# Key and value tiles in alternation, keys scaled by one column per head, and a width projection that reads dense, batch-major columns

## The chip, the core and the metric

The kernel runs on one core of a Trainium2 chip. Five engines work side by side and are ordered by semaphores alone: TensorE (PE, its weight loads are PEld), VectorE (DVE), ScalarE (ACT), GpSimd (POOL), and SyncE (SP), which here issues most of the transfers. The metric is the time of one execution on the device in microseconds. Before the change it is 1305.32 us, the median of three runs (1304.85 to 1305.49).

## The reference, cut to what matters

The program computes an encoder, two passes of a state space layer ("hydra") in a 128-wide bottleneck, paged attention with a key and value cache, and a gated feed-forward part. The changed stretch lies between the second hydra pass and the query projections:

```python
# u: output of two hydra passes, tokens x 128; xmid: their input
h = alpha * xmid + (1.0 - alpha) * h
h = xmid + h                                    # (1 + alpha) xmid + (1 - alpha) u
h = h @ w_up.T + b_up                           # the width projection, 128 -> 512
x = x + (x_cond + h)                            # x2: 1024 tokens (32 sequences of 32) x 512
k = rmsnorm(x @ Wk.T, k_norm_w)                 # 8 heads of 128; norm over each head
v = x @ Wv.T                                    # 8 heads of 128
k = rope(k, pos)                                # cos/sin tables, halves of a head exchanged
q = rope(rmsnorm(x @ Wq.T, q_norm_w), pos)      # 32 heads of 128
```

## The kernel before, in words

**Layout.** The hidden state x2T holds 512 features (4 blocks of 128 partitions) by 1024 tokens, batch-major (column 32 b + s). Inside the hydra part, u and xmid are stored the other way round (column 32 s + b), with 128 features on the partitions.

**Width projection (L1277 to L1288 on VectorE, L1663 to L1667 on TensorE, L818 on ScalarE, L598 on GpSimd).** ScalarE copies u from PSUM in two halves (L810). VectorE scales u by 1-alpha (L1278) and adds (1+alpha) xmid (L1279). TensorE makes eight f32 matmuls of 128x512 (L1666); to deliver batch-major columns it reads u through a rearranged view, in which neighbouring columns lie 32 elements apart. VectorE evicts each with bias and residual into x2T (L1287). x2T is then split into two f16 parts, high by ScalarE (x16 part 0), low by GpSimd (part 1).

**Weights.** Wk, Wv and Wq come in slots of 512 x 512 (1 MB), table `WSLOTS`: two of keys, two of values, eight of queries. SyncE loads slot n into one of two landing buffers as soon as slot n-2 is split. `split_weights(n)` makes two f16 parts of it: high by ScalarE (L744), low by VectorE (L1159).

**A tile.** A projected tile is 128 tokens by 512 columns (4 heads): twelve f16 matmuls of 128x512 (L1676; four blocks by three products of parts) into one of PSUM's banks 0 to 3. There are 16 key tiles, 16 value tiles and 64 query tiles, always eight to a weight slot. In a key tile ScalarE squares it (L823, L825; with a sum per head for two of the four heads), VectorE multiplies by the cosine and sine tables (L1295, L1298: `rotate`, results in ab) and sums the squares of the other heads (L1302), GpSimd adds the two products (L606), ScalarE takes the root of the mean square (L830), VectorE inverts it (L1306) and multiplies the whole tile, 128x512, by it (L1310, `normalise_key`). TensorE transposes the four heads (L1690, `turn_heads`) into banks 4 to 7, and the transposed tile is split in f16 parts by ScalarE (L835) and VectorE (L1315, `key_low`) into a staging buffer, from which SyncE stores four blocks of 1 MB. A value tile is only split in two f16 parts, by ScalarE (L881) and VectorE (L1335), into four buffers (vo16), each stored in one transfer of 256 KB.

**Order.** It is written out by hand for each engine: all key tiles, then all value tiles, then the queries in four turns of 16. TensorE reuses a bank of PSUM four tiles later, after VectorE has read it. TensorE's transposes of key tile n-2 stand behind the projection of key tile n; VectorE scales tile n-1 after rotating tile n.

**Beside it.** The value cache is converted to two f16 parts in 32 chunks of 256 KB, with ScalarE (high part L852, and the issue of loads and stores L842, L847) and GpSimd (low part, L601): one chunk per key tile, one for two value tiles, one for two query tiles of the first turn.

## Time and profile before

| | |
|---|---|
| median of three runs | 1305.32 us |
| the profiled execution | 1304.87 us |
| its span | 1303.1 us |
| busy: PE / DVE / ACT / POOL | 1188.1 / 895.1 / 740.6 / 664.7 us |
| width projection, first to last matmul | 214.36 to 228.5 us |
| key tiles, then value tiles (TensorE) | 228.3 to about 305, to 343.8 us |
| query tiles (TensorE) | 343.8 to 541.8 us |
| transfers, whole span | 207.55 MB, 159 GB/s on average |

Busy times are averages over stages with different limits. The stretch that the change touches is about 140 us of 1303, from 205 to 344 us; what counts is where TensorE waits inside it. In the listings a time is in us from the start of the span; a bracket behind an instruction of the timeline gives how long its engine had been idle, and what released it.

### The profile page before, as it was taken

Reading aid. Unit: us, or ns where it says so; the run is one execution under the profiler, and the core shown is the slowest. Engines: PE = TensorE matmul, PEld = TensorE weight load, DVE = VectorE, ACT = ScalarE, POOL = GpSimd, SP = SyncE. Lnnn points to the kernel's source line nnn. Section 1 sums busy time; section 2 is a strip of 40 time slices with the busy share of each in tenths; the row PEclk is TensorE's granted clock in tenths of the full one; section 3 lists DMA queues with packets and bytes.
Section 4 is the critical chain, followed back from the end, with each engine's and each line's share of the span. In section 5 each row is a group of like instructions: output and inputs, shape, how many; then the busy total and the mean of one; then the engine's idle time right before and its main releaser. Section 6 shows DMA issues by size and latency. Waiting matters only on the chain.

```text
span 1303.1 us, 32853 instructions
## 1 busy us (share of the span) xinstructions
PE 1188.1 (91%) x9497; PEld 772.8 (59%) x9497; DVE 895.1 (69%) x1925; ACT 740.6 (57%) x1691; POOL 664.7 (51%) x1104
## 2 busy tenths in 40 slices
PE   0779897779999999889999999999999998999994
PEld 0544644334455555378888888888888884444442
DVE  4836584785587888778888888888888875332335
ACT  1225553554566775477777777777777774231223
POOL 3711002663367885577777777777777750000020
PEclk9968998989999999889999999999999999999996
DMA  6300000439757763577777777777777788844001
GB/s 140 122 0 1 1 0 33 151 115 300 258 176 224 211 217 94 150 193 211 213 210 210 209 209 210 210 209 209 210 210 211 210 227 246 245 128 132 1 1 66
DMA packets 152926, 207.55 MB, mean 159 GB/s; under 512 B 16545, under 2 KB 106913, under 8 KB 152610
## 3 DMA queue, kind: packets, MB, share of 16 engines
q1 hardware_dynamic: 133746, 180.86, 49.8%
q10 hardware_dynamic: 19120, 25.96, 6.1%
q8 instruction: 29, 0.48, 0.2%
q14 instruction: 31, 0.25, 0.1%
HBM read 154.33 MB, written 52.43 MB: 159 GB/s over the span
## 4 chain that ended last, share of the span: by engine, by line
PE 79%; DVE 7%; issue 4%; ACT 3%; POOL 2%; ACTq 2%; DMA 1%; POOLq 0%; SPq 0%; DVEq 0%
PE psum L1757 13%; PE psum L1786 13%; PE psum L1836 13%; PE psum L1676 12%; PE psum L1771 9%; PE psum L1789 2%; PE psum L1534 2%; PE psum L1690 2%; PE psum L1769 2%; DMA vn_s<-vo 1%; PE psum L1579 1%; PE psum L1666 1%; PE psum L1759 1%; PE psum L1553 1%; DVE condT L1152 1%
## 5 line engine op out<-in xcount | busy, mean ns | idle before, releaser
L1676 PE MATMUL psum<-w,x 128*128 128x512 f16 x1152 | 265.5, 383 | 2.1 <-DVE vo L1335 2.1
L1378 DVE CUSTOM_DVE_ANT_0 prob<-psum,mask,nrow 128x544 f32<-128x544 f32 x256 | 199.5, 779 | 88.1 <-PE psum L1759 85.8
L653 POOL TENSOR_SCALAR prob<-prob,ri 128x544 f32<-128x544 f32 x256 | 184.3, 720 | 109.1 <-DVE ri L1385 99.9
L1757 PE MATMUL psum<-kring,q 128*128 128x512 f16 x768 | 224.5, 383 | 3.5 <-DVE mx L1378 2.0
L962 ACT ACTIVATE phi<-psum 128x512 f16<-128x512 f32 (+1 forms) x256 | 165.9, 649 | 106.5 <-PE psum L1771 106.5
L1786 PE MATMUL psum<-phi,vring 128*128 128x128 f16 x2048 | 206.7, 219 | 1.7 <-DVE plo L1391 1.7
L1391 DVE TENSOR_TENSOR plo<-psum,phi 128x512 f16<-128x512 f32 (+1 forms) x256 | 193.8, 758 | 14.6 <-ACT phi L962 6.4
L954 ACT ACTIVATE prob<-prob,mx 128x544 f32<-128x544 f32 x256 | 191.6, 749 | 6.8
L618 POOL COPY kring<-KT 128x256 f32 x512 | 188.3, 399 | 14.1 <-issue 6.6
L1676 PEld LDWEIGHTS psum<-w,x 128*128 128x128 f16 x1152 | 113.6, 99 | 125.1 <-issue 5.8
L1786 PE MATMUL psum<-plo,vring 128*128 128x128 f16 x1024 | 184.7, 219 | 0.0
L1836 PE MATMUL psum<-wo,o 128*128 128x512 f16 x768 | 166.9, 379 | 2.7 <-DVE o L1443 2.7
L1786 PEld LDWEIGHTS psum<-phi,vring 128*128 128x128 f16 x2048 | 168.1, 98 | 1.9 <-ACT phi L962 1.9
L1771 PE MATMUL psum<-pkb,prob 128*128 128x128 f32 x1024 | 158.8, 278 | 4.0 <-POOL prob L653 4.0
L1759 PE MATMUL psum<-kring,q 128*128 128x32 f16 x768 | 137.6, 179 | 0.0
L1836 PEld LDWEIGHTS psum<-wo,o 128*128 128x128 f16 x768 | 75.1, 98 | 91.9 <-issue 2.9
L1771 PEld LDWEIGHTS psum<-pkb,prob 128*128 128x128 f32 x1024 | 114.4, 142 | 19.5 <-POOL prob L653 4.5
L1757 PEld LDWEIGHTS psum<-kring,q 128*128 128x128 f16 x768 | 75.5, 98 | 68.2 <-issue 6.3
L623 POOL TENSOR_TENSOR ab<-ab 128x512 f32<-128x512 f32 x64 | 81.2, 1269 | 55.0 <-DVE ab L1298 53.9
L698 POOL TENSOR_TENSOR x2T<-x2T,hT 128x4096 f32<-128x4096 f32 x1 | 9.3, 9323 | 181.2 <-DVE hT L1455 181.2
L1786 PEld LDWEIGHTS psum<-plo,vring 128*128 128x128 f16 x1024 | 100.2, 98 | 1.4
L1295 DVE TENSOR_TENSOR ab<-psum,tabs 128x512 f32<-128x512 f32 x80 | 55.0, 687 | 44.2 <-ACT stage L825 35.5
(279 smaller groups left out, 1957.2 us busy)
## 6 DMA issues: line engine op xcount, KB each, us to landing
vring<-vc_s SPq DMA_DIRECT2D x512, 128.0 KB, 3.0
q_s<-stage SPq DMA_DIRECT2D x16, 1024.0 KB, 5.6
o_s<-oring SPq DMA_DIRECT2D x32, 512.0 KB, 2.6
q<-q_s SPq DMA_DIRECT2D x31, 512.0 KB, 3.2
oland<-o_s SPq DMA_DIRECT2D x8, 1792.0 KB, 12.1
KT<-in_vc ACTq DMA_DIRECT2D x32, 256.0 KB, 2.9
vc_s<-KT ACTq DMA_DIRECT2D x32, 256.0 KB, 3.3
wland<-in_wqT SPq DMA_DIRECT2D x8, 1024.0 KB, 10.0
```

Of the source, the lines that this page charges most:

```text
L618: pool.tensor_copy(kring[:, par, n, :], KT[:, ds(page * (HK * S), HK * S)]).then_inc(s_kc, 1)
L653: pool.tensor_scalar(prob[:, slot, :], prob[:, slot, :], ri[:, slot:slot + 1], PSCALE, ALU.mult, ALU.mult).then_inc(s_pn, 1)
L954: act.activation(prob[:, slot, :], prob[:, slot, :], ACT.Exp, bias=mx[:, slot:slot + 1], scale=-1.0, accum_out=rs[:, slot:slot + 1]).then_ ...
L962: act.activation(phi[:, half, LC * u:LC * u + LC + P * u], turned(u), ACT.Copy).then_inc(s_ph, 1)
L1378: dve.tensor_tensor_reduce(out=prob[:, slot, :], in0=score(k), in1=mask[:, k // 8 % 2, :], scale=nrow[:, k // 8 % 2, group(k):group(k) + 1 ...
L1391: dve.tensor_tensor(plo[:, half, at], turned(u), phi[:, half, at], ALU.subtract).then_inc(s_pl, 1)
L1676: mm = pe.matmul(out, lhsT=lhsT, rhs=rhs, start=(k == 0 and a + b == 0), stop=(k == KC - 1 and a == 1))
L1757: pe.matmul(s[:, 0:LC].rearrange("p (a c) -> p a c", c=S), lhsT=q, rhs=kring16[:, par, 0:NPP, l, S * g:S * g + S], start=m == 0, stop=m == 2)
L1759: mm = pe.matmul(s[:, LC:LK], lhsT=q, rhs=kring16[:, par, NPP, l, S * g:S * g + S], start=m == 0, stop=m == 2)
L1771: mm = pe.transpose(bank(4 + u)[:, P * c:P * c + P], prob[:, slot, P * c:P * c + P], G("ident"))
L1786: pe.matmul(o, lhsT=vring[:, par, c, l, D * g:D * g + D], rhs=part[:, half, at], start=(c == 0 and l == 0 and part is phi), stop=False)
L1836: mm = pe.matmul(bank(m), lhsT=o16[:, par, a, r, P * m:P * m + P], rhs=wo16[:, par, b, r, :], start=first and par + r + n == 0, stop=last ...
```

## The change

Three things are rearranged.

1. Tiles. `KV_ORDER` is the new order on TensorE, VectorE, ScalarE and GpSimd: two key tiles, then value and key tiles in turn (k0 k1 v0 k2 v1 k3 ... v5 k7), v6 v7 k8 k9, again in turn (v8 k10 ... v13 k15), v14 v15. Key and value weights alternate in the slots, so that the first value weights are needed at the third tile. Splits of weights, cache chunks and the stores of keys move to other tiles; the value tiles' f16 buffers move into the lower part of KT. The two first key stores, for which ScalarE waits ahead of the query tiles, are issued after the store of value tile 13, the other two after the last value tile.
2. Scaling of keys. One VectorE instruction of 128x512 with a broadcast operand becomes four of 128x128, each with one column as its scalar.
3. Width projection. ScalarE's copy of u carries the factor (1 in the first hydra pass, 1-alpha in the second). VectorE writes (1+alpha) xmid + u in two halves into a new buffer ub (a free part of cacc), batch-major, before it splits the first weights. TensorE reads ub densely, after both halves.

```diff
-WSLOTS = [("wkT", n) for n in range(2)] + [("wvT", n) for n in range(2)] + [("wqT", n) for n in range(HK)]
+WSLOTS = [(name, n) for n in range(2) for name in ("wkT", "wvT")] + [("wqT", n) for n in range(HK)]
+KV_ORDER = [("k", 0), ("k", 1)] + [t for n in range(6) for t in (("v", n), ("k", n + 2))] + \
+    [("v", 6), ("v", 7), ("k", 8), ("k", 9)] + [t for n in range(8, 14) for t in (("v", n), ("k", n + 2))] + [("v", 14), ("v", 15)]
+K_AT = [KV_ORDER.index(("k", n)) for n in range(KTILES)]
+V_AT = [KV_ORDER.index(("v", n)) for n in range(VTILES)]
...
+        ub = cacc[:, 2, :]
...
-        vo16 = [vo[:, n, :].bitcast(F16).rearrange("p (l n) -> p l n", l=2) for n in range(4)]
+        vo16 = [KT[:, WCOLS * n:WCOLS * n + WCOLS].bitcast(F16).rearrange("p (l n) -> p l n", l=2) for n in range(4)]
...
+                if n in (8, 10):
+                    load_weights(4 + (n - 8) // 2)
+                if n == 13:
+                    store_keys(0)
+            store_keys(1)
...
+            chunk = 0
+            for kind, n in KV_ORDER:
+                if kind == "k":
+                    pool.wait_ge(s_ab, n + 1)
+                    pool.tensor_tensor(ab[:, n % 4, 0, :], ab[:, n % 4, 0, :], ab[:, n % 4, 1, :], ALU.add).then_inc(s_add, 1)
+                if kind == "k" or n % 2 == 0:
+                    cache_low(chunk)
+                    chunk += 1
...
+                after(act, s_pj, [0, 0, K_AT[7] + 1, V_AT[7] + 1, K_AT[15] + 1][n] if n < 5 else WTILES * (n - 1))
...
-                    act.activation(u[:, HALF * h:HALF * h + HALF], bank(2 + h), ACT.Copy).then_inc(s_u, 1)
+                    act.sem_inc(s_seen, 1)
+                    act.activation(u[:, HALF * h:HALF * h + HALF], bank(2 + h), ACT.Copy, scale=alpha[:, ds(i + 2, 1)]).then_inc(s_u, 1)
...
+            def value_high(n):
+                act.wait_ge(s_pj, V_AT[n] + 1)
+                if n >= 4:
+                    act.wait_ge(s_vst[n % 4], 16 * (n // 4))
+                act.activation(vo16[n % 4][:, 0], bank(V_AT[n] % 4), ACT.Copy, scale=1 / WSCALE).then_inc(s_vh, 1)
+
+            chunk = 0
+            for kind, n in KV_ORDER:
+                if kind == "k":
+                    act.wait_ge(s_pj, K_AT[n] + 1)
+                    if n >= 2:
+                        act.wait_ge(s_red, n - 1)
+                    squares(ksq[n % 2], K_AT[n], kms[:, n, :])
+                    if n >= 1:
+                        key_rms(n - 1)
+                    if n >= 2:
+                        key_high(n - 2)
+                    if n == 0:
+                        split_weights(1, 1)
+                    elif n == 15:
+                        split_weights(4, 0)
+                else:
+                    value_high(n)
+                    if n == 14:
+                        key_rms(KTILES - 1)
+                    elif n == 6:
+                        split_weights(2, 0)
+                    elif n == 7:
+                        split_weights(3, 1)
+                if kind == "k" or n % 2 == 0:
+                    cache_high(chunk)
+                    chunk += 1
             for n in range(KTILES - 2, KTILES):
                 key_high(n)
-            act.wait_ge(s_red, KTILES)
-            for n in range(VTILES):
-                act.wait_ge(s_pj, KTILES + n + 1)
-                if n >= 4:
-                    act.wait_ge(s_vst[n % 4], 16 * (n // 4))
-                act.activation(vo16[n % 4][:, 0], bank(n % 4), ACT.Copy, scale=1 / WSCALE).then_inc(s_vh, 1)
-                if n % WTILES == 1:
-                    split_weights(3 + n // WTILES, 3 + n // WTILES)
-                if n % 2 == 0:
-                    cache_high(KTILES + n // 2)
+            split_weights(5, 1)
...
+            for h in range(2):
+                sl = slice(HALF * h, HALF * h + HALF)
+                dve.wait_ge(s_u, 5 + h)
+                dve.scalar_tensor_tensor(out=ub.rearrange("p (b s) -> p s b", s=S)[:, 16 * h:16 * h + 16, :],
+                                         in0=xmid[:, sl].rearrange("p (s b) -> p s b", b=B), scalar=alpha[:, 1:2],
+                                         in1=u[:, sl].rearrange("p (s b) -> p s b", b=B), op0=ALU.mult, op1=ALU.add).then_inc(s_ub, 1)
             split_weights(0, 0)
-
-            dve.wait_ge(s_u, 6)
-            prep(dve.tensor_scalar(u[:, :], u[:, :], alpha[:, 2:3], None, ALU.mult))
-            dve.scalar_tensor_tensor(out=u[:, :], in0=xmid[:, :], scalar=alpha[:, 1:2], in1=u[:, :],
-                                     op0=ALU.mult, op1=ALU.add).then_inc(s_u, 1)
...
-                x = heads(ab[:, n % 4, 0, :])
-                dve.tensor_tensor(x, x, bc(kms[:, n, :], 2, [P, REP, D]), ALU.mult).then_inc(s_kn, 1)
+                for r in range(REP):
+                    x = ab[:, n % 4, 0, D * r:D * r + D]
+                    dve.tensor_scalar(x, x, kms[:, n, r:r + 1], None, ALU.mult).then_inc(s_kn, 1)
...
+            def value_low(n):
+                dve.wait_ge(s_vh, n + 1)
+                dve.scalar_tensor_tensor(out=vo16[n % 4][:, 1], in0=bank(V_AT[n] % 4), scalar=1 / WSCALE,
+                                         in1=vo16[n % 4][:, 0], op0=ALU.mult, op1=ALU.subtract).then_inc(s_ve, 1)
+
+            for kind, n in KV_ORDER:
+                if kind == "k":
                     dve.wait_ge(s_sq, 3 * n + 3)
                     if n >= 4:
                         dve.wait_ge(s_turn, n - 3)
-                    rotate(n, 2)
+                    rotate(n, K_AT[n], 2)
                     sum_squares(ksq[n % 2], kms[:, n, :])
-                    if n % WTILES == 1:
-                        split_weights(n // WTILES + 1, n // WTILES + 1)
-                if 1 <= n <= KTILES:
-                    normalise_key(n - 1)
-                if n >= 2:
-                    key_low(n - 2)
-
-            for n in range(VTILES):
-                dve.wait_ge(s_vh, n + 1)
-                dve.scalar_tensor_tensor(out=vo16[n % 4][:, 1], in0=bank(n % 4), scalar=1 / WSCALE,
-                                         in1=vo16[n % 4][:, 0], op0=ALU.mult, op1=ALU.subtract).then_inc(s_ve, 1)
-                if n % WTILES == 1:
-                    split_weights(3 + n // WTILES, 3 + n // WTILES)
+                    if n == 0:
+                        split_weights(1, 1)
+                    if n >= 1:
+                        normalise_key(n - 1)
+                    if n >= 2:
+                        key_low(n - 2)
+                    if n == 15:
+                        split_weights(4, 0)
+                else:
+                    value_low(n)
+                    if n == 14:
+                        normalise_key(KTILES - 1)
+                    elif n == 6:
+                        split_weights(2, 0)
+                    elif n == 7:
+                        split_weights(3, 1)
+            for n in range(KTILES - 2, KTILES):
+                key_low(n)
+            split_weights(5, 1)
...
-                          rhs=u[:, :].rearrange("p (s b) -> p b s", b=B)[:, 16 * h:16 * h + 16, :],
+                          rhs=ub[:, HALF * h:HALF * h + HALF],
...
+            def bank_read(at):
+
+                kind, n = KV_ORDER[at]
+                pe.wait_ge(s_ab if kind == "k" else s_ve, n + 1)
+
+            for at, (kind, n) in enumerate(KV_ORDER):
+                slot = 2 * (n // WTILES) + (kind == "v")
                 if n % WTILES == 0:
-                    next_weights(n // WTILES)
-                if n in (0, 4):
+                    next_weights(slot)
+                if kind == "k" and n in (0, 4):
                     pe.wait_ge(s_xl, n + KC)
-                if n >= 4:
-                    pe.wait_ge(s_ab, n - 3)
-                projected(n // WTILES, n)
-                if n >= 2:
-                    turn_heads(n - 2, n - 2, s_kn)
-
-            for n in range(VTILES):
-                m = n % TILES
-                if n % WTILES == 0:
-                    next_weights(2 + n // WTILES)
-                if n < 4:
-                    pe.wait_ge(s_ab, KTILES - 3 + n)
-                else:
-                    pe.wait_ge(s_ve, n - 3)
-                projected(n // WTILES, n)
-                if n < 2:
-                    turn_heads(KTILES - 2 + n, KTILES - 2 + n, s_kn)
-
-            pe.wait_ge(s_ve, VTILES)
+                if at >= 4:
+                    bank_read(at - 4)
+                projected(slot % 2, n, at)
+                if kind == "k" and n >= 2:
+                    turn_heads(n - 2, n - 2, s_kn, REP)
+                elif kind == "v" and n >= 14:
+                    turn_heads(n, n, s_kn, REP)
+            for at in range(KTILES + VTILES - 4, KTILES + VTILES):
+                bank_read(at)
```

Not shown: `turn_heads` waits for four signals a key tile, `projected` and `rotate` take the bank from the place in the order, the rotation tables signal another semaphore and VectorE waits for them at once, and alpha has a fourth column.

VectorE between the hydra loop and the key tiles, before (`u`, and after `cacc`, is the operand of the width projection, `w` the f16 weights):

```order
L1159 SCALAR_TENSOR_TENSOR w<-wland,w 128x2048 [waits s_wh]
L1278 TENSOR_SCALAR u<-u,alpha 128x1024 [waits s_u]
L1279 SCALAR_TENSOR_TENSOR u<-xmid,alpha,u 128x1024 [waits s_prep]
L1287 SCALAR_TENSOR_TENSOR x2T<-psum,pka,x2T 128x512 [waits s_xc,s_up]
L1287 SCALAR_TENSOR_TENSOR x2T<-psum,pka,x2T 128x512 [waits s_up] x7
L1295 TENSOR_TENSOR ab<-psum,tabs 128x512 [waits s_sq,s_tab]
L1298 TENSOR_TENSOR ab<-psum,tabs 128x4x64 x2
L1302 TENSOR_REDUCE kms<-vo 128x2
```

and after:

```order
L1304 SCALAR_TENSOR_TENSOR cacc<-xmid,alpha,u 128x16x32 [waits s_u] x2
L1185 SCALAR_TENSOR_TENSOR w<-wland,w 128x2048 [waits s_wh]
L1314 SCALAR_TENSOR_TENSOR x2T<-psum,pka,x2T 128x512 [waits s_xc,s_up]
L1314 SCALAR_TENSOR_TENSOR x2T<-psum,pka,x2T 128x512 [waits s_up] x7
L1322 TENSOR_TENSOR ab<-psum,tabs 128x512 [waits s_sq]
L1325 TENSOR_TENSOR ab<-psum,tabs 128x4x64 x2
L1329 TENSOR_REDUCE kms<-vo 128x2
L1185 SCALAR_TENSOR_TENSOR w<-wland,w 128x2048 [waits s_wh]
```

The weight split stood ahead of the passes over u and now stands behind the writing of ub; the second weight split now stands behind the first key tile.

VectorE around one key tile in the steady part, before:

```order
L1295 TENSOR_TENSOR ab<-psum,tabs 128x512 [waits s_turn,s_sq]
L1298 TENSOR_TENSOR ab<-psum,tabs 128x4x64 x2
L1302 TENSOR_REDUCE kms<-vo 128x2
L1306 RECIPROCAL kms<-kms 128x4 [waits s_kr1]
L1310 TENSOR_TENSOR ab<-ab,kms 128x512 [waits s_add,s_kr2]
L1315 TENSOR_TENSOR stage<-psum,stage 128x4x128 [waits s_eh]
```

and after, for a key tile and a value tile (`KT` is where the value tile's parts now lie):

```order
L1322 TENSOR_TENSOR ab<-psum,tabs 128x512 [waits s_turn,s_sq]
L1325 TENSOR_TENSOR ab<-psum,tabs 128x4x64 x2
L1329 TENSOR_REDUCE kms<-vo 128x2
L1333 RECIPROCAL kms<-kms 128x4 [waits s_kr1]
L1338 TENSOR_SCALAR ab<-ab,kms 128x128 [waits s_add,s_kr2]
L1338 TENSOR_SCALAR ab<-ab,kms 128x128 x3
L1343 TENSOR_TENSOR stage<-psum,stage 128x4x128 [waits s_eh]
L1348 SCALAR_TENSOR_TENSOR KT<-psum,KT 128x512 [waits s_vh]
```

The scaling has become four instructions, and a value tile's low part stands behind each key tile.

TensorE from the width projection to the fourth projected tile, before:

```order
L1666 MATMUL psum<-u,pka 128x512 [waits s_u]
L1666 MATMUL psum<-u,pka 128x512 x7
L1676 MATMUL psum<-w,x 128x512 [waits s_xl,s_wl,s_wh]
L1676 MATMUL psum<-w,x 128x512 x35
L1690 MATMUL psum<-pkb,ab 128x128 [waits s_kn]
L1690 MATMUL psum<-pkb,ab 128x128 x3
L1676 MATMUL psum<-w,x 128x512 x12
L1690 MATMUL psum<-pkb,ab 128x128 [waits s_kn]
L1690 MATMUL psum<-pkb,ab 128x128 x3
```

and after:

```order
L1704 MATMUL psum<-cacc,pka 128x512 [waits s_ub]
L1704 MATMUL psum<-cacc,pka 128x512 x7
L1714 MATMUL psum<-w,x 128x512 [waits s_xl,s_wl,s_wh]
L1714 MATMUL psum<-w,x 128x512 x23
L1714 MATMUL psum<-w,x 128x512 [waits s_wl,s_wh]
L1714 MATMUL psum<-w,x 128x512 x23
L1728 MATMUL psum<-pkb,ab 128x128 [waits s_kn]
L1728 MATMUL psum<-pkb,ab 128x128 x3
L1714 MATMUL psum<-w,x 128x512 [waits s_ab]
L1714 MATMUL psum<-w,x 128x512 x11
```

Before, three key tiles stand in a row on one weight slot; now the wait for the second slot stands behind two key tiles, and a value and a key tile stand ahead of the first transposes.

## Rows read from the trace of the kernel before

**Rows 1.** The page's chain that ended last, share of the span by engine.

```profile
PE 79%; DVE 7%; issue 4%; ACT 3%; POOL 2%; ACTq 2%; DMA 1%; POOLq 0%; SPq 0%; DVEq 0%
```

**Rows 2.** The chain in order of time: start us, us, what (records).

```profile
126.11 6.12 PE psum L1579 x14
...
214.36 14.12 PE psum L1666 x16
...
313.94 9.79 DMA vn_s<-vo
...
332.56 8.61 DMA vn_s<-vo
343.82 7.94 PE psum L1676 x36
...
411.40 2.59 PE psum L1676 x12
414.43 2.59 PE psum L1676 x12
```

**Rows 3.** Stretches: us, busy (instructions) of PE, PEld, DVE, ACT, POOL, clock, DMA share, GB/s.

```profile
221.00:228.00 7.00, 7.00 (x9) 1.56 (x8) 3.00 (x4) 2.64 (x5) 4.64 (x4) 1.00 0.01 2
...
256.00:300.00 44.00, 35.38 (x162) 16.83 (x161) 39.81 (x73) 23.56 (x81) 29.69 (x21) 0.92 0.43 140
...
306.00:324.00 18.00, 17.67 (x83) 7.84 (x82) 6.79 (x8) 6.70 (x11) 4.57 (x3) 1.00 1.00 329
```

**Rows 4.** Timeline of one key tile: start us, us, engine, line, operation [idle before].

```profile
259.53 0.41 DVE L1302 TENSOR_REDUCE kms<-vo 128x2 f32<-128x256 f32 x1
259.69 1.26 POOL L606 TENSOR_TENSOR ab<-ab 128x512 f32<-128x512 f32 x1 [0.93 <-DVE ab L1298]
...
260.06 1.45 DVE L1310 TENSOR_TENSOR ab<-ab,kms 128x512 f32<-128x512 f32 x1
260.92 1.60 POOL L601 TENSOR_TENSOR KT<-KT 128x512 f16<-128x512 f32 x1
...
261.43 0.68 DVE L1315 TENSOR_TENSOR stage<-psum,stage 128x512 f16<-128x512 f32 x1
...
263.29 0.41 DVE L1302 TENSOR_REDUCE kms<-vo 128x2 f32<-128x256 f32 x1
```

**Rows 5.** Timeline from the last u to the first key tiles, VectorE, ScalarE, GpSimd.

```profile
207.61 0.60 ACT L810 ACTIVATE u<-psum 128x512 f32<-128x512 f32 x1 [0.41 <-PE psum L1660]
208.10 1.90 ACT L744 ACTIVATE w<-wland 128x2048 f16<-128x2048 f32 x1
210.03 2.29 DVE L1159 SCALAR_TENSOR_TENSOR w<-wland,w 128x2048 f16<-128x2048 f32 x1 [3.17 <-ACT w L744]
...
216.48 0.75 DVE L1287 SCALAR_TENSOR_TENSOR x2T<-psum,pka,x2T 128x512 f32<-128x512 f32 x1 [2.17 <-PE psum L1666]
...
217.26 0.63 ACT L818 ACTIVATE x<-x2T 128x512 f16<-128x512 f32 x1 [7.26 <-DVE x2T L1287]
217.97 1.16 POOL L598 TENSOR_TENSOR x<-x2T,x 128x512 f16<-128x512 f32 x1 [108.75 <-ACT x L818]
...
236.62 2.86 DVE L1159 SCALAR_TENSOR_TENSOR w<-wland,w 128x2048 f16<-128x2048 f32 x1 [0.30 <-ACT w L744]
```

**Rows 6.** Matmuls of two lines: ns min/median/max, first and last start.

```profile
L1666 PE MATMUL psum<-u,pka x16: 1035/1038/1222, 214.4 to 227.4; 128*128 128x512 f32 x16
...
L1579 PE MATMUL psum<-xpad,tapw x56: 589/592/612, 115.5 to 181.3; 128*128 128x512 f32 x56
```

**Rows 7.** VectorE instructions of two lines: ns min/median/max, first and last start.

```profile
L1140 DVE TENSOR_SCALAR whi<-wgat,cmask x32: 271/282/1307, 29.8 to 81.9; 64x128 f16<-64x128 f32 x32
...
L1310 DVE TENSOR_TENSOR ab<-ab,kms x16: 846/1448/1453, 239.6 to 302.3; 128x512 f32<-128x512 f32 x16
```

**Rows 8.** ScalarE by line and form: busy us, mean ns | idle before.

```profile
L724 ACT ACTIVATE hbuf<-psum,bias 128x512 f32<-128x512 f32 x16 | 10.9, 687 | 25.0 <-PE psum L1546 24.9
...
L727 ACT ACTIVATE xmid<-psum,pka 128x512 f32 x2 | 2.2, 1122 | 30.1 <-PE psum L1553 30.1
```

70 lines of the change are left out of this document (24 added, 46 removed).

## The prediction

> **What bounds the kernel now.** The page's chain of waits comes first: TensorE carries 79% of it [rows 1], so what counts is where TensorE waits. The same chain in order of time shows where the changed stretch begins and ends [rows 2]: the width projection starts at 214.36 us and ends at 228.5, where the key projections begin; the first query tile starts at 343.82. From there a query tile costs TensorE 3.03 us (414.43 minus 411.40), 2.59 for its twelve projection matmuls and 0.44 for its transposes. Without any wait, 32 key and value tiles would cost 32 x 2.59 + 16 x 0.44 = 90 us; they take 115.3. So 25 us are waits.
>
> The table by stretches says of what kind [rows 3]. In the key stretch (256 to 300) VectorE is busy 39.8 of 44 us at a transfer share of 0.43; in the value stretch (306 to 324) VectorE is busy 6.8 of 18 and the transfer engines are full (1.00, 329 GB/s). The timeline of a key tile shows VectorE going round in 3.76 us (263.29 minus 259.53, reduction to reduction), of which the scaling by the norm, L1310, is 1.37 from start to next start (261.43 minus 260.06) [rows 4]. In the value stretch the chain runs over two stores of value tiles, 9.79 and 8.61 us [rows 2]. One half is bound by VectorE, the other by transfers, and alternating tiles lays one beside the other.
>
> **The front.** ScalarE delivers the second half of u at 208.21 (the first 1.0 earlier) and its part of the weight split at 210.0; VectorE splits from 210.03 to 212.32, then makes two passes over u, and TensorE starts at 214.36 [rows 2, 5]. The eight width matmuls take 14.12 us, two records each of 1038 ns, also from 221 to 228 where the granted clock is 1.00 [rows 2, 3, 6]. The convolution's matmuls have the same shape, but read the elements of a row one behind the other: 592 ns a record, seven in 6.12 us, 0.874 each [rows 2, 6]. I take the strided reading as the cause and 8 x 0.874 = 7.0 us after.
>
> The factor 1-alpha moves into ScalarE's copy of u, which is made anyway with a scale: nothing. VectorE writes ub in two halves, from 207.3 and from 208.4 on. No row has a VectorE write with steps of 128 bytes. Below, a pass of this size with two operands is 0.68 (L1315 [rows 4]); above, ScalarE's strided xmid write takes 1122 against 687 ns for its dense twin, 1.63 times [rows 8], which makes 1.12. I take 1.12, as it is the only row with such steps: ready at 209.5, TensorE starts at 209.6 and is through at 216.6. The split still waits for ScalarE until 210.03 and ends at 212.32; only then VectorE evicts the first projection, so a slower ub is hidden by the split and the pass over u that is gone. Evictions take 0.75, then ScalarE 0.63 and GpSimd 1.16 a tile [rows 5]. GpSimd is the slowest of the three, so the fourth low half, for which key tile 0 waits, comes at 212.35 + 0.75 + 0.63 + 4 x 1.2 = 218.6. Key tile 0 starts at 218.7 instead of 228.5: **9.8 us earlier**.
>
> A rule of the Trainium skill speaks against this part ("SBUF — State Buffer", section "Door 1: The DMA port swizzle"): the buffer is served in lines of 16 bytes, and an access that goes to a new line pays. By it the penalty is moved to VectorE's write and not removed; the 1.63 times of rows 8 agrees in kind. By it the front comes out as above, as long as the weight split ends after ub.
>
> **The start of the joint stage.** Two tiles in, TensorE needs the first value weights. Key tile 0 ends at 221.3; ScalarE squares it (an estimate of 0.9) and splits (1.90), to 224.2; VectorE's part takes 2.29 with GpSimd idle and 2.86 with GpSimd at work [rows 5], here the latter. Value tile 0 starts at 227.2 where TensorE is free at 223.9: 3.3 us of wait.
>
> **The steady pair.** TensorE: 2.59 + 3.03 = 5.62 us for a value and a key tile. VectorE: 3.76 - 1.37 for a key tile without its scaling, 0.62 for a value tile (like L1315 with overlap), and four one-column scalings. Undisturbed one takes 0.28 (median of L1140, half the partitions, same columns); while GpSimd worked, L1140 reached 1.31 [rows 7]. Bounds for the four: 1.1 and 5.2. I go by the nearest row and the order of events: L1310 itself takes 1448 beside GpSimd and 846 alone [rows 7]. GpSimd's addition starts at 259.69 and ends at 260.95, 0.9 after a scaling would begin; a cache half follows it at 260.92 [rows 4] and takes about 1.2 undisturbed. So the first scaling waits for the addition (1.0), the second for the cache half (1.1), and the last two find GpSimd idle, whose next addition waits for VectorE: 2.2 to 2.7. I take 2.2; VectorE then needs 3.76 - 1.37 + 2.2 + 0.62 = 5.2 a pair, under 5.62. A scaled tile is there 5.0 after the next key tile's projection and TensorE asks for it at 5.2: hidden, by little. ScalarE (23.6 of 44 us in the key stretch, so 2.0 a key tile, and 0.6 + 0.3 for a value tile and half a cache chunk) and GpSimd (29.7 of 44, so 2.5, and 0.8) stay under it [rows 3]. Value stores leave one per 5.6 us with three pairs, 17 us, until their buffer is needed, against a store of 9.79 at full engines: those waits go.
>
> The Trainium skill has the collision as a rule ("SBUF — State Buffer", section "Who interferes with whom"): VectorE in a two-port mode and GpSimd exclude each other for a whole instruction, and the first to issue holds the ports. The 1307 ns of rows 7 agrees. With a GpSimd instruction ahead of each of the four, this rule gives rival A.
>
> **The joins.** Six pairs from 227.2 end at 260.9, value tile 6 at 263.5. The third weight split is queued behind it: 0.7 + 1.9 + 2.3, so key tile 8 starts at 268.5 where TensorE is free at 266.1 (2.4 of wait). Key tiles 8 and 9 are neighbours, so the transposes of tile 7 stand before it is scaled: 1.5 more, value tile 8 at 276.0. Six pairs: 309.7. Then value tile 14, whose transposes wait 2.2 for the scaling of key tile 14; value tile 15; the transposes of key tile 15, on VectorE behind a split and a value tile, about 2; the last bank is read at 319.7. **The queries start at 319.7 instead of 343.8, 24.1 us earlier**, and nothing behind is changed.
>
> One cost there is bounded only. Ahead of the first query tile ScalarE waits for two key stores of 1 MB, issued after value tile 13, near 306. At 329 GB/s [rows 3] they take 6.4 us, with other transfers in the way about 12: 318. ScalarE is at its fifth split until about 321. From 0 to 10 us; I take none.
>
> **Sum.** The profiled execution took 1304.87 us (span 1303.1): 1304.9 - 24.1 = 1280.8, forecast **1281**. The median of the runs, 1305.32, is 0.45 above it.
>
> **Rivals.**
> A: every scaling waits for GpSimd. At 1.31 each VectorE needs 3.01 + 5.2 = 8.2 a pair against 5.62; over 14 pairs 36 us, more than the 24 gained: 1317, slower. It decides from (24.1/14 + 5.62 - 3.01)/4 = 1.08 us a scaling. For it: the 1307 ns. Against: GpSimd has 3.3 us of work a pair, and its next addition waits for VectorE. 5%.
> A', the milder form: 3.3 for the four, 6.3 a pair, 0.7 x 14 = 10 us: 1291. 10%.
> B: the strided reading is not what makes the width matmuls slow. Then they take 14.1 from 209.6, key tile 0 starts at 223.7: 5 lost, 1286. Against it stands the full clock beside 1038 ns. 5%.
> C: transfers crowd at the end. Four key stores, three value stores, a weight tile and five cache chunks are 8 MB around 308 to 333, 320 GB/s, as dense as the old value stretch. If ScalarE waits for them 10 us: 1291. Against: TensorE's four banks are a lead. 8%.
>
> **How the numbers follow.** 72% for the forecast, by itself 1276 (the last waits of the joins vanish, 5 us) to 1288. With A', B and C the range is 1274 to 1294; A is left out. 0.2%, 2.6 us, is about what a measurement of this kernel can tell from no change. Faster 0.94 (all but A and a tail of A' and C together), same 0.02, slower 0.04.
>
> **What would show it.** Width matmuls at 592 ns a record; key tile 0 at 218 to 219; a pair in 5.6 to 5.8 us; the one-column scalings at a mean of 0.5 to 0.6 us; no wait on value stores; the first query tile at 318 to 322 and all behind it shifted as a block. Wrong if a pair takes over 6.3 us, if the scalings' mean is above 1 us, or if ScalarE stands on a key store when the queries begin.

## The result, and the profile after

The kernel after takes 1293.24 us (median of 4 runs, 1291.98 to 1299.46) beside 1305.40 (4 runs, 1304.85 to 1305.81) for the kernel before: ratio 0.9916, 95% interval 0.9888 to 0.9943. It is 12.2 us faster; the forecast was 24. The time lies inside the forecast's range, 1274 to 1294, but near the end that only the rivals A' and C had opened; the forecast by itself ended at 1288.

The profiled execution took 1299.46 us (span 1297.7), 6.2 above the median. The page of the kernel after, its span and the chain that ended last:

```profile
span 1297.7 us, 32908 instructions
...
PE 82%; DVE 7%; issue 4%; ACT 3%; POOL 2%; ACTq 1%; POOLq 0%; DVEq 0%
```

TensorE's share of the chain rose from 79% [rows 1] to 82%, and the DMA share is gone from it. Two marks cut the difference into pieces: the last transposes of u (the `utok` wait, ahead of the width projection) and the first query tile (a group of 36 matmuls). In the timeline of the kernel before, the first mark and the first key tile:

```profile
206.92 0.66 PE L1660 MATMUL psum<-pkb,utok 128*128 128x128 f32 x4 [0.35 <-DVE utok L1272]
...
228.31 7.95 PE L1676 MATMUL psum<-w,x 128*128 128x512 f16 x36
```

Between the marks the kernel before takes 136.9 us (206.92 to 343.82, the latter in [rows 2]), the kernel after 124.0 (212.07 to 336.05): **12.9 us** gained. Ahead of the first mark the profiled execution is 5.15 us late and behind the second one 2.37; 12.9 - 5.15 - 2.37 = 5.4 is the difference of the spans. Nothing shows that the 5.15 are the change's: of eight other traces of kernels with the same code up to this point (below), three have the mark at 205.5 to 208.5 us and five at 211.2 to 212.1. What decides between the two isn't known. So the marks measure the change, and a single span doesn't.

The front, in the timeline of the kernel after (start us, us, engine, line, operation, idle before and who ended it):

```profile
212.07 0.66 PE L1698 MATMUL psum<-pkb,utok 128*128 128x128 f32 x4 [0.35 <-DVE utok L1298]
212.67 2.04 DVE L1304 SCALAR_TENSOR_TENSOR cacc<-xmid,alpha,u 128x512 f32<-128x512 f32 x2 [0.65 <-ACT u L823]
...
214.76 7.13 PE L1704 MATMUL psum<-cacc,pka 128*128 128x512 f32 x16 [2.02 <-DVE cacc L1304]
...
223.73 5.34 PE L1714 MATMUL psum<-w,x 128*128 128x512 f16 x24 [1.84 <-POOL x L608]
```

The sixteen records of the width projection take 7.13 us instead of 14.12 [rows 2, 6]; the first key tile starts 11.66 us behind the mark instead of 21.39 (206.92 to 228.31). Of these 9.7 us, 4.7 are gained ahead of the first width matmul (2.69 us behind the mark instead of 7.44) and 5.0 from there to the key tile.

TensorE in the joint stage, same view (L1714 projects a tile in 12 records, L1728 transposes):

```profile
232.44 7.03 PE L1714 MATMUL psum<-w,x 128*128 128x512 f16 x24 [3.37 <-DVE w L1185]
239.31 0.60 PE L1728 MATMUL psum<-pkb,ab 128*128 128x128 f32 x4
...
244.92 0.60 PE L1728 MATMUL psum<-pkb,ab 128*128 128x128 f32 x4
...
251.32 0.65 PE L1728 MATMUL psum<-pkb,ab 128*128 128x128 f32 x4 [0.61 <-DVE ab L1338]
...
269.05 0.60 PE L1728 MATMUL psum<-pkb,ab 128*128 128x128 f32 x4
...
278.68 5.28 PE L1714 MATMUL psum<-w,x 128*128 128x512 f16 x12 [3.84 <-issue]
...
289.26 0.66 PE L1728 MATMUL psum<-pkb,ab 128*128 128x128 f32 x4 [1.87 <-DVE ab L1338]
...
324.83 0.60 PE L1728 MATMUL psum<-pkb,ab 128*128 128x128 f32 x4
...
330.29 0.66 PE L1728 MATMUL psum<-pkb,ab 128*128 128x128 f32 x4 [2.27 <-DVE ab L1338]
...
335.14 0.66 PE L1728 MATMUL psum<-pkb,ab 128*128 128x128 f32 x4 [1.60 <-DVE ab L1338]
336.05 7.93 PE L1714 MATMUL psum<-w,x 128*128 128x512 f16 x36 [0.25 <-issue]
```

A pair (a value tile and a key tile) takes 5.6 us (239.31 to 244.92), the next 6.4 (244.92 to 251.32); of the eleven pairs four take 6.4, the others 5.6 to 5.8. Two groups are slow by themselves: the 24 records at 232.44 take 7.03 instead of 5.34, the 12 at 278.68 take 5.28 instead of 2.75. Both stand behind a wait of over 3 us, and the table by stretches has the granted clock there (columns as in [rows 3]):

```profile
232.00:236.00 4.00, 3.56 (x11) 1.43 (x12) 3.96 (x8) 0.00 (x0) 3.67 (x3) 0.68 0.62 194
...
279.00:284.00 5.00, 5.00 (x14) 1.94 (x13) 2.37 (x2) 0.01 (x1) 0.00 (x0) 0.50 0.15 52
```

0.50 is the lower level, 1.2 GHz: key tile 8 ran wholly at it. What makes some pairs long is in the timeline of VectorE and GpSimd over two key tiles:

```profile
247.49 1.27 POOL L618 TENSOR_TENSOR ab<-ab 128x512 f32<-128x512 f32 x1 [3.24 <-DVE ab L1325]
...
247.85 3.41 DVE L1338 TENSOR_SCALAR ab<-ab,kms 128x128 f32<-128x128 f32 x4
248.71 2.27 POOL L611 TENSOR_TENSOR KT<-KT 128x512 f16<-128x512 f32 x2
...
253.80 1.27 POOL L618 TENSOR_TENSOR ab<-ab 128x512 f32<-128x512 f32 x1 [2.81 <-DVE ab L1325]
...
254.17 2.48 DVE L1338 TENSOR_SCALAR ab<-ab,kms 128x128 f32<-128x128 f32 x4
255.02 1.15 POOL L611 TENSOR_TENSOR KT<-KT 128x512 f16<-128x512 f32 x1
```

Four scalings take 2.48 us where one cache half of GpSimd follows its addition, and 3.41 where two do. Five of the sixteen key tiles have 3.4. Those of the second tile, one by one (ns min/median/max, first and last start), and over the whole stage (busy us, mean ns):

```profile
L1338 DVE TENSOR_SCALAR ab<-ab,kms x4: 273/626/1191, 254.2 to 256.4; 128x128 f32<-128x128 f32 x4
```

```profile
L1338 DVE TENSOR_SCALAR ab<-ab,kms 128x128 f32<-128x128 f32 x64 | 42.8, 728 | 0.6
```

The shortest takes 273 ns, one that meets a GpSimd instruction up to 1191. The mean is 728 ns. At the last key tile, where no GpSimd instruction is left beside them, the four take 0.88 us together:

```profile
334.21 0.88 DVE L1338 TENSOR_SCALAR ab<-ab,kms 128x128 f32<-128x128 f32 x4
```

That is as much as the one broadcast instruction takes undisturbed (0.846 us, [rows 7]). By themselves the four cost nothing; what they cost, they cost beside GpSimd.

### The profile page after: what moved, and what is told of

It is laid out like the page before. It is cut to its first block, busy times and chain, and to the rows that moved or that the text cites. A ratio compares the mean times of both kernels' runs of the same rounds, so it can differ in the third digit from the quotient of the medians.

```text
span 1297.7 us, 32908 instructions
## 1 busy us (share of the span) xinstructions
PE 1183.9 (91%) x9497; PEld 774.6 (60%) x9497; DVE 915.9 (71%) x1974; ACT 740.1 (57%) x1691; POOL 653.8 (50%) x1104
## 4 chain that ended last, share of the span: by engine, by line
PE 82%; DVE 7%; issue 4%; ACT 3%; POOL 2%; ACTq 1%; POOLq 0%; DVEq 0%
PE psum L1714 15%; PE psum L1792 13%; PE psum L1821 13%; PE psum L1871 13%; PE psum L1806 9%; PE psum L1728 2%; PE psum L1824 2%; PE psum L1572 2%; PE psum L1804 2%; PE psum L1617 1%; DVE ab L1338 1%; PE psum L1591 1%; PE psum L1794 1%; PE psum L1895 1%; DVE condT L1178 1%
## 5 line engine op out<-in xcount | busy, mean ns | idle before, releaser
L1714 PE MATMUL psum<-w,x 128*128 128x512 f16 x1152 | 265.9, 383 | 9.3 <-issue 4.1
L1714 PEld LDWEIGHTS psum<-w,x 128*128 128x128 f16 x1152 | 113.4, 99 | 132.1 <-issue 15.9
L635 POOL TENSOR_TENSOR ab<-ab 128x512 f32<-128x512 f32 x64 | 81.2, 1269 | 59.5 <-DVE ab L1325 58.5
## 6 DMA issues: line engine op xcount, KB each, us to landing
vring<-vc_s SPq DMA_DIRECT2D x512, 128.0 KB, 3.1
```

Of the source, the lines that this page charges most:

```text
L1714: mm = pe.matmul(out, lhsT=lhsT, rhs=rhs, start=(k == 0 and a + b == 0), stop=(k == KC - 1 and a == 1))
```

## The experiments

Ten more measurements were made, two of them repeats, in three groups (e1 to e4, e5 to e8, e9 and e10), each beside its own runs of the kernel before (medians 1308.21, 1306.17 and 1307.95 us), and the ratios are to these. "Stretch" is the time between the two marks, in one trace of each kernel.

| Kernel | us (median) | Ratio, 95% interval | Stretch us | Pairs | Wait, then key tile 8 |
|---|---|---|---|---|---|
| before | | 1 | 136.9 | | |
| after | 1293.24 | 0.9916, 0.9888 to 0.9943 | 124.0 | 5.6 / 6.4 | 3.84, 5.28 |
| after, again (e8_again) | 1296.16 | 0.9917, 0.9896 to 0.9939 | 124.0 | 5.6 / 6.4 | 3.84, 5.28 |
| front alone (e1_front) | 1297.90 | 0.9910, 0.9875 to 0.9944 | 128.0 | | |
| four scalings alone (e2_scale) | 1323.39 | 1.0107, 1.0073 to 1.0141 | 153.0 | | |
| after, one scaling (e3_one) | 1285.02 | 0.9807, 0.9763 to 0.9851 | 114.1 | 5.6 | 2.27, 4.25 |
| after, matmuls in the waits (e4_fill) | 1293.87 | 0.9876, 0.9841 to 0.9912 | 121.3 | 5.6 / 6.4 | 0.87, 2.75 |
| after, small second cache half (e5_small) | 1294.15 | 0.9904, 0.9875 to 0.9932 | 119.7 | 5.6 | 3.14, 4.04 |
| one scaling, third split early (e6_early) | 1286.02 | 0.9860, 0.9827 to 0.9893 | 116.8 | 5.6 | 0.31, 2.75 |
| one scaling, second and third early (e7_best) | 1282.39 | 0.9816, 0.9793 to 0.9839 | 113.2 | 5.6, the first 6.4 | 0.30, 2.75 |
| the same again (e10_both) | 1286.85 | 0.9845, 0.9817 to 0.9872 | 113.4 | 5.6, the first 6.5 | 0.30, 2.75 |
| one scaling, second early (e9_second) | 1282.92 | 0.9804, 0.9777 to 0.9831 | 111.8 | 5.6, the first 6.4 | 2.27, 4.44 |

**The parts by themselves.** The kernel before with the third part alone, the front:

```diff
-            split_weights(0, 0)
-            dve.wait_ge(s_u, 6)
-            prep(dve.tensor_scalar(u[:, :], u[:, :], alpha[:, 2:3], None, ALU.mult))
...
+            for h in range(2):
+                dve.wait_ge(s_u, 5 + h)
+                dve.scalar_tensor_tensor(out=ub.rearrange("p (b s) -> p s b", s=S)[:, 16 * h:16 * h + 16, :], ...
+            split_weights(0, 0)
```

> The kernel before with part 3 alone (ub written batch-major in halves ahead of the weight split, ScalarE's scaled copy, dense reads by TensorE); tiles and scaling as before. My theory: the front was forecast rightly, and in the profiled execution of the changed kernel the first key tile comes 11.8 us after ScalarE's last-but-one u copy begins instead of 21.7: so 9.9 us of gain by itself, about 1295.4 us, width matmuls 592 ns a record, the key and value stretch unchanged at 115 us. Rival: the front's gain is eaten by the transfer-bound value stretch, whose stores and cache chunks then start earlier but take the same engines: about 1300, with the first query tile only 5 us earlier.

It takes 1297.9 us, 10 less than the runs of before beside it. From the mark to the first key tile it is 11.7 us (207.95 to 219.62) instead of 21.4: 9.7 gained, the whole of the front. The stage behind it takes 116.3 against 115.5. So the front stands by itself and is neither helped nor spoiled by the new order. By time the front alone (0.9910) can't be told from the whole change (0.9916); only the stretch shows what the other two parts add, 4.0 us.

```profile
210.63 8.83 PE L1672 MATMUL psum<-cacc,pka 128*128 128x512 f32 x16 [2.02 <-DVE cacc L1284]
219.62 7.93 PE L1682 MATMUL psum<-w,x 128*128 128x512 f16 x36 [0.16 <-POOL x L600]
```

Here the sixteen records of the width projection took 8.83 us, 1.7 more than in the kernel after, as they did in two more traces below (in one of these the granted clock was 0.50 from 213 to 215 us), and the first key tile came no later: it waits for GpSimd's low halves of x2T, and not for the last width matmul.

The kernel before with the second part alone, the scaling:

```diff
-                dve.tensor_tensor(x, x, bc(kms[:, n, :], 2, [P, REP, D]), ALU.mult).then_inc(s_kn, 1)
+                for r in range(REP):
+                    x = ab[:, n % 4, 0, D * r:D * r + D]
+                    dve.tensor_scalar(x, x, kms[:, n, r:r + 1], None, ALU.mult).then_inc(s_kn, 1)
```

> The kernel before with part 2 alone (four one-column scalings a key tile instead of one broadcast instruction). Theory: each scaling that meets a GpSimd instruction waits for its end; in the all-key stretch there are GpSimd's addition and one cache half a tile, so four take 2.4 us instead of 1.37 and the key tile goes from 3.76 to 4.8 us; over 14 tiles that is 14 us slower, about 1319. Rival (the scalings themselves are cheap and the alternation is what lets GpSimd pile up): 0.28 each, 3.5 us a tile, about 1302.

It is slower than before by 1.1%, 4 us more than expected, and its stretch is 16 us longer. In its timeline:

```profile
249.63 2.48 DVE L1311 TENSOR_SCALAR ab<-ab,kms 128x128 f32<-128x128 f32 x4
250.48 1.15 POOL L601 TENSOR_TENSOR KT<-KT 128x512 f16<-128x512 f32 x1
...
252.16 1.11 PE L1691 MATMUL psum<-pkb,ab 128*128 128x128 f32 x4 [2.28 <-DVE ab L1311]
...
253.07 4.00 PE L1677 MATMUL psum<-w,x 128*128 128x512 f16 x12
```

Here no value tile lies between, and yet the four take 2.48 us against 1.37 for the one they replace [rows 4]: 1.1 more a key tile. In a stage where VectorE sets the pace TensorE pays that in full, and at every second tile again in clock: behind a wait of 2.28 us the transposes take 1.11 instead of 0.60, and the next tile 4.00 instead of 2.75. VectorE goes round in 4.8 us, as expected, and in 5.4 where it waits 0.54 for the squares of such a slow tile.

**The order without the four scalings.** The kernel after with the one broadcast instruction put back (the diff above, reversed):

> The changed kernel with one broadcast scaling of 128x512 a key tile instead of four. Theory: every second pair no longer takes 6.4 us but 5.62 (six pairs, 4.9 us), the third weight split starts about 1 us earlier, so 5 to 8 us faster than the changed kernel, 1285 to 1288. Rival (the 6.4 us pairs come from transfers or ScalarE, not from the scalings): no difference, 1292 to 1293, pairs still alternate 5.6 and 6.4.

1285.0 us, the median of three runs (1282.55 to 1289.42; a fourth, 5175.6, is left out), ratio 0.9807 with the widest interval of all. TensorE in its timeline:

```profile
232.25 5.34 PE L1713 MATMUL psum<-w,x 128*128 128x512 f16 x24 [3.37 <-DVE w L1185]
237.43 0.60 PE L1727 MATMUL psum<-pkb,ab 128*128 128x128 f32 x4
...
265.52 0.60 PE L1727 MATMUL psum<-pkb,ab 128*128 128x128 f32 x4
...
273.56 4.25 PE L1713 MATMUL psum<-w,x 128*128 128x512 f16 x12 [2.27 <-issue]
...
282.08 0.66 PE L1727 MATMUL psum<-pkb,ab 128*128 128x128 f32 x4 [1.06 <-DVE ab L1337]
...
315.84 0.61 PE L1727 MATMUL psum<-pkb,ab 128*128 128x128 f32 x4
...
325.94 7.93 PE L1713 MATMUL psum<-w,x 128*128 128x512 f16 x36 [0.28 <-issue]
```

and VectorE's groups of the joint stage (222 to 336), then the scaling beside GpSimd:

```profile
L1337 DVE TENSOR_TENSOR ab<-ab,kms 128x512 f32<-128x512 f32 x16 | 22.6, 1410 | 0.5
```

```profile
245.62 1.26 POOL L618 TENSOR_TENSOR ab<-ab 128x512 f32<-128x512 f32 x1 [2.79 <-DVE ab L1325]
...
245.98 1.45 DVE L1337 TENSOR_TENSOR ab<-ab,kms 128x512 f32<-128x512 f32 x1
246.84 2.72 POOL L611 TENSOR_TENSOR KT<-KT 128x512 f16<-128x512 f32 x2
```

Every pair takes 5.6 to 5.7 us, and the stretch falls from 124.0 to 114.1. The sixteen scalings cost VectorE 22.6 us where the sixty-four cost 42.8. One long instruction waits once, for the addition, and then holds what it shares with GpSimd: the cache halves behind it wait, and they can afford to (2.72 for two instead of 2.27). Four short ones give way to each GpSimd instruction that comes in between. The rule that the prediction weighed, from the Trainium skill ("SBUF — State Buffer", section "Who interferes with whom"), says that of GpSimd and VectorE in a two-port mode whoever issues first holds the shared ports for a whole instruction; the 273 and 1191 ns above agree with it.

**Is it the second cache half?** The kernel after, with GpSimd's cache half behind a value tile cut to 16 of its 512 columns from the fourth chunk on (so most of these low halves isn't computed):

```diff
-                    cache_low(chunk)
+                    cache_low(chunk, 512 if kind == "k" or chunk < 3 else 16)
```

> The changed kernel (four scalings) in which GpSimd's low part of the cache chunks at value tiles, from the fourth chunk on, is computed over 16 columns instead of 512 (the rest of these low parts is left out). Theory: in every second pair the third scaling waits for the second cache half; with it almost gone the four take 2.4 us in every pair, pairs are 5.62 without exception, 5 us faster than the changed kernel, as far as this cause goes: 1287 to 1289. Rival (the alternation of 5.6 and 6.4 comes from something else at even value tiles, such as ScalarE's cache copy or its transfers): pairs stay as they are.

The four scalings stay four:

```profile
247.13 2.49 DVE L1338 TENSOR_SCALAR ab<-ab,kms 128x128 f32<-128x128 f32 x4
247.98 1.33 POOL L611 TENSOR_TENSOR KT<-KT 128x512 f16<-128x512 f32 x2
```

They now take 2.5 us at each key tile but the last, none takes 3.41, and every pair is 5.6 to 5.8 us long. So the 6.4 us pairs come from the second cache half. The stretch falls by 4.3 us, to 119.7. The time doesn't show it: 1294.15 instead of the 1287 to 1289 expected, 2.0 us less than the kernel after on the same chip, with overlapping intervals of the two ratios.

**Is it the clock?** The kernel after, with 12 and 14 matmuls that nobody reads, ahead of the waits for the second weight split (value tile 0) and the third (key tile 8):

```diff
+FILL = {("v", 0): 12, ("k", 8): 14}
...
+                if (kind, n) in FILL:
+                    for k in range(FILL[kind, n]):
+                        pe.matmul(bank(at % 4), lhsT=x16[:, 0, k % 4, 0:P], rhs=x16[:, 0, k % 4, 0:HALF], start=True, stop=True)
```

> The changed kernel with 12 and 14 extra f16 matmuls of 128x512 into the free bank, placed ahead of TensorE's waits for weights at value tile 0 and key tile 8, so that TensorE is not idle there (26 extra matmuls whose result is overwritten). Theory: after these waits the clock of TensorE is granted at half for a while (key tile 8 took 5.07 us instead of 2.59, the first value and key tile 6.87 instead of 5.2): without idle time the tiles behind run at full clock, 3 to 5 us faster than the changed kernel, 1288 to 1290. Rival (the slow tiles are slow for their operands, or the extra matmuls cost what they give): 1292 or later.

```profile
276.89 2.75 PE L1715 MATMUL psum<-w,x 128*128 128x512 f16 x12 [0.87 <-DVE w L1186]
...
284.95 1.12 PE L1729 MATMUL psum<-pkb,ab 128*128 128x128 f32 x4 [2.28 <-DVE ab L1339]
285.86 6.60 PE L1715 MATMUL psum<-w,x 128*128 128x512 f16 x24
```

With TensorE at work through the wait, key tile 8 takes 2.75 us instead of 5.28. But the clock then falls one wait later, at the transposes of tile 7 (1.12 instead of 0.66, and the 24 records behind them 6.60 instead of 5.34), so of 2.5 us won 0.9 are left (267.22 to 292.30 = 25.08, against 269.05 to 295.03 = 25.98). The first value tile ran at full clock too, 1.8 more, though the kernel with one scaling shows that without extra matmuls. The stretch is 121.3, 2.7 less; by time the kernel isn't to be told from the one after, and the 1288 to 1290 expected didn't come. That key tile 8 is slow for the clock and not for its operands is shown; filling the waits gains little, as the next wait takes the clock down.

**Moving the splits.** Now with one scaling, for the joins. The third split (key tiles 8 to 11) behind key tile 7 instead of value tile 6:

```diff
                     squares(ksq[n % 2], K_AT[n], kms[:, n, :])
+                    if n == 7:
+                        split_weights(2, 0)
...
-                    elif n == 6:
-                        split_weights(2, 0)
```

> One broadcast scaling, and the third weight split moved from value tile 6 to key tile 7 on ScalarE and VectorE, where its old weights have just been used for the last time. Theory: the wait of 2.3 us ahead of key tile 8 goes and with it the half clock behind it (key tile 8 took 4.1 us there instead of 2.6): 3.5 to 4 us faster than with one broadcast scaling alone, 1280 to 1283. Rival (VectorE, which then does the split ahead of the scaling of key tile 6, makes TensorE wait for that scaling instead): no gain.

The wait at key tile 8 falls to 0.31 us, but the transposes of key tile 7 then wait 4.12 instead of 1.06, and the 24 records after them take 7.03 instead of 5.34. The stretch is 116.8, and the rival of the expectation is what came; 1.7 of that is the half clock at the first value tile, which this execution had and the kernel with one scaling had not, so 115.1 against 114.1. VectorE still has both splits ahead of the scaling of tile 7, so it is done with it no earlier: 59.6 us behind the first key tile, 57.9 without the 1.7, against 58.5. The wait was moved, not removed. Its time, 1286.0, is no different from 1285.0 either, and outside the 1280 to 1283 expected.

The second split moved as well, right behind the first:

```diff
             split_weights(0, 0)
+            split_weights(1, 1)
```

> As the one before, and the second weight split done right behind the first on ScalarE and behind the evictions of the width projection on VectorE, both of which are idle there for 3 to 4.5 us. Theory: value tile 0 no longer waits 3.4 us, and no half clock behind it: 3 to 5 us faster than the one before, 1276 to 1279, and faster than the changed kernel by 14 to 16. Rival: ScalarE's f16 copies of the hidden state, behind the second split, start later and hold the first key tile back by as much.

> The changed kernel once more, unaltered, beside the others on one chip: its time varied between 1292.0 and 1299.5 where the stretch that the change touches took the same. Theory: what varies is the granted clock in the hydra part ahead of it and the output projection behind it, which every version shares: 1291 to 1300 again, median about 1293, while the kernel before scatters as well (1304.2 to 1312.6). Rival: the changed kernel scatters more than the one before because of its own waits.

TensorE in the timeline of the kernel with both splits moved:

```profile
220.18 10.52 PE L1712 MATMUL psum<-w,x 128*128 128x512 f16 x48 [0.16 <-POOL x L608]
...
275.49 1.12 PE L1726 MATMUL psum<-pkb,ab 128*128 128x128 f32 x4 [4.12 <-DVE ab L1338]
276.39 7.28 PE L1712 MATMUL psum<-w,x 128*128 128x512 f16 x24
```

Four tiles run as one block of 48 records: the wait of 3.37 us ahead of the first value tile is gone, and the half clock behind it; but the first pair takes 6.4 us, with a wait of 0.67 for VectorE's scaling. 1282.39 us, above the 1276 to 1279 expected, and 13.8 less than the kernel after beside it (1296.16), with intervals of the ratios that don't touch. The stretches differ by 10.8; where the other 3 us lie isn't shown. The kernel after, repeated, came out at 1294.15 to 1296.72, 3 us above the median expected and with less scatter than the kernel before beside it (1302.29 to 1310.77); it has the ratio of its first measurement to 0.0001 and every wait of the stretch to 0.1 us.

> The kernel after with one broadcast scaling and with only the second weight split moved forward, right behind the first one; the third stays behind value tile 6. Theory (each wait of TensorE costs its own length and then a stretch at half clock, and a split moved ahead of a join only moves the wait from key tile 8 to the transposes of key tile 7): the first value tile starts without a wait as in the kernel with both splits moved, the wait at key tile 8 is back (2.3 us, then 4.1 instead of 2.6 us for the tile), but that at the transposes shrinks from 4.1 to about 1.1; from the first width matmul to the first query tile 107 to 110.5 us against 110.5 with both moved, and the time is 0 to 3 us less than e10's. Rival (the third split moved is what gains): the stretch is 113 us or more and the time 2 to 4 us above e10's.

> The kernel with one scaling and both the second and the third weight split moved forward, once more, beside the one that moves only the second. 1280 to 1284 us, the stretch from the first width matmul to the first query tile 110 to 111 us, the transposes of key tile 7 waiting 4.1 us for VectorE. If the gain over the kernel after is no more than a difference between executions, it comes out at 1287 or above.

The second split moved and the third left where it was: the stretch is 111.8, the shortest, and 1.4 to 1.6 us below that with both moved (113.2, 113.4). From the first width matmul to the first query tile it is 109.1, inside the 107 to 110.5 expected. In its trace the wait at key tile 8 is back at 2.27 and the tile takes 4.44; the transposes of tile 7 wait 1.24. By time it is 3.9 us below its neighbour (1282.92 against 1286.85), 0.9 more than expected, and the intervals overlap (0.9777 to 0.9831, 0.9817 to 0.9872). The rival, that the third split moved is what gains (a stretch of 113 or more), is refuted: moved alone it gave nothing, and left out it gave the shortest stretch. The repeated kernel came out 4.5 us above its first measurement and above the 1280 to 1284 expected, 0.15 under the 1287 that was to speak for a mere difference between executions, with the same stretch: medians of different groups differ by that much. What holds over both groups is that these kernels are 1.3% to 2.2% faster than before and faster than the kernel after.

## Why the prediction was wrong by half

**The front was right.** Forecast 9.8 us; 9.7 in the profile after and 9.7 with the front alone. The steps came out: records of 7.13/16 = 446 ns on average start to start (the forecast 0.874 a matmul, measured 0.89), ub in 2.04 us for the two halves (forecast 2 x 1.12), the first key tile 11.66 us behind the mark. Rival B, that strided reading is not what makes the width matmuls slow, is refuted: the same matmuls, reading as many bytes densely, take half the time, both at a granted clock of 1.00 ([rows 3], and 1.00 from 214 to 222 us in the kernel after). And key tile 0 waits for GpSimd, as forecast.

**The start of the stage was right, its clock was not priced.** The first value tile waits 3.37 us (forecast 3.3). Behind it 24 records took 1.7 us longer, at a granted clock of 0.68. This is not tied to the four scalings: behind the same wait of 3.37 the kernel with one scaling kept its clock (5.34 us for 24), and e5_small, e6_early and e8_again didn't. The loss could have been read ahead of the result: in the kernel before, behind a wait of 3.78 us, a tile takes 5.28 instead of 2.75.

```profile
276.11 1.11 PE L1690 MATMUL psum<-pkb,ab 128*128 128x128 f32 x4 [3.78 <-DVE ab L1310]
277.01 5.28 PE L1676 MATMUL psum<-w,x 128*128 128x512 f16 x12
```

**The steady pair: this step failed.** The prediction took 2.2 us for four scalings, "the last two find GpSimd idle", and so had them hidden in every pair. That is the order of events where one cache half stands in the queue, and the trace has 2.48 there. Behind each even value tile GpSimd has the value tile's cache half in its queue right behind the key tile's, and the third scaling meets it: 3.41, a pair of 6.4 us. The code shown ahead of the prediction has it (`if kind == "k" or n % 2 == 0`); the prediction counted GpSimd's work a pair and not its place. This is rival A' (3.3 for the four, 6.3 a pair), at four pairs of eleven and not at all of its 14, so it cost less there than its 10 us. In the two runs of pairs it cost 1.65 us (239.31 to 269.05 = 29.74, against 28.09 from 237.43 to 265.52 with one scaling) and 1.81 (289.26 to 324.83 = 35.57, against 33.76).

**The joins: right in kind, too small.** Forecast 2.4 us ahead of key tile 8; measured 3.84, and the tile at half clock another 2.5, which stood in the sum as nothing. With one scaling it is 2.27 and 1.5. The three waits behind it are near their forecast: 1.87 for 1.5, 2.27 for 2.2, 1.60 for about 2. VectorE comes to the join later, as it had little slack before it and has more scalings there, and its split then stands behind a cache half of GpSimd, 2.98 us instead of 2.29:

```profile
275.27 1.15 POOL L611 TENSOR_TENSOR KT<-KT 128x512 f16<-128x512 f32 x1 [1.27 <-ACT KT L865]
275.60 2.98 DVE L1185 SCALAR_TENSOR_TENSOR w<-wland,w 128x2048 f16<-128x2048 f32 x1
```

With this cache half cut (e5_small) the split takes 2.28 and the wait is 3.14, 0.70 less: the same collision. Against the kernel with one scaling this join cost 1.59 us up to the start of key tile 8 and 2.06 from there to the transposes of tile 7, the last waits (2.27 and 1.60) 1.12.

The account of the stretch, the kernel after against that with one scaling: 1.7 clock at the first value tile, 1.65 + 1.81 pairs, 1.59 + 2.06 + 1.12 joins = 9.9, which is 124.0 - 114.1. All but the first come with the four scalings, 8.2 us: 3.5 in the pairs and 4.8 in the joins. The expectation of the kernel with one scaling had 4.9 for the pairs.

**The forecast was one of another kernel.** It had the first query tile 101.0 us behind the first key tile. The kernel after takes 112.3 (223.73 to 336.05), that with one scaling 102.4 (223.54 to 325.94). The alternation does what the prediction said of it, to 1.4 us, about what the clock costs at key tile 8 (4.25 instead of 2.75); what it was to gain went back into the scalings. By parts, from the stretches: front 8.9 alone (9.7 at its own end), order 114.1 instead of 128.0, so 13.9, four scalings minus 9.9; the sum is 12.9.

In the prediction's own terms the 112.3 - 101.0 = 11.3 us too many are: 3.5 in the pairs, where the four scalings were to be hidden; 4.7 of clock, which wasn't priced, 1.7 at the first value tile and 3.0 at key tile 8 and the transposes behind it; 1.4 for the longer wait at key tile 8; 1.7 in small differences, about half of them behind value tile 14. So two terms failed, the scalings' place in the pair and the clock behind the waits; and with one scaling the waits are short enough that all but 1.4 us of the 11.3 go, part of it by luck, as the clock held at the first value tile.

**What was right besides.** No value store is waited for, and they land in a median of 3.7 us. Rival C, key stores at the end, cost nothing: the first query tile waits 0.25. Rival A (1.31 each) didn't come: the mean is 728 ns, between the 0.5 to 0.6 that were to show the forecast right and the 1 us that was to show it wrong. "Wrong if a pair takes over 6.3 us": four did.

Open: what decides whether TensorE's clock falls at a given wait. Behind 3.37 us it fell in some executions and not in others.

## What to carry to other kernels

Where another engine works on the same memory in a queue without gaps, count what is in that queue beside each short instruction, in order, and not its work per round: splitting one instruction of VectorE into four, which alone cost as much as the one, turned one wait into two or three. A term that is under its bound by 0.4 us (5.2 against 5.62) has little cover, and its error comes back several times: in the pairs, in each join behind them, and in the clock. And where a change leaves a wait of TensorE, the wait can cost a second time in clock, here 1.3 to 2.5 us where it did; so a wait is worth more than its length, but only if it goes: filling it or moving it moved most of the loss to the next wait.

## What the hardware showed

- VectorE's scaling of 128x512 as one broadcast instruction takes 1.45 us beside GpSimd, as four of 128x128 it takes 2.48 with one more GpSimd instruction in its queue and 3.41 with two; undisturbed they take as much as the one, 0.88 us for the four and 0.846 for the one.
- A float32 matmul over 512 columns that lie 128 bytes apart takes two records of 1038 ns [rows 6]; densely read, all sixteen records are done in 7.13 us, 0.45 each. Little of it moves to the writer: VectorE wrote the two strided halves in 2.04 us, 0.7 more than two passes at the 0.68 of [rows 4].
- Behind a wait of 3.84 us TensorE ran key tile 8 at a granted clock of 0.50 (1.2 GHz), in 5.28 us instead of 2.75; behind 2.27 us it took 4.25 and 4.44, behind 0.31 it took 2.75, and so it did behind 0.87 with 14 more matmuls ahead. Not every such wait costs clock: behind the 2.27 us at 330.29 the next tile took 2.75.
